# The same instructions in another order on TensorE, ACT and DVE

**Profiler page.** One profiled execution on the slowest core, in us unless ns is written; L12 is line 12 of the kernel. 1 busy time (PEld: TensorE's weight loads), 2 busy tenths in 40 slices (PEclk: granted clock), 3 DMA queues, 4 the chain that ended last, 5 costly groups with the idle time before them and its releaser, 6 DMA issues.

```text
span 49.9 us, 960 instructions
## 1 busy us (share of the span) xinstructions
PE 40.6 (81%) x296; PEld 22.6 (45%) x296; DVE 27.4 (55%) x109; ACT 25.3 (51%) x80; POOL 9.0 (18%) x27
## 2 busy tenths in 40 slices
PE   0999998999999798699999999999999957460000
PEld 0333325457786594357453545654375515330000
DVE  2000002352569579840994649089966987968730
ACT  0640004039037507997749891919375295067910
POOL 5960000000000000000000065783056600000000
PEclk9999999999999999999999999999999999999975
DMA  0589999950000000000035828568910000000211
GB/s 0 41 323 397 328 390 380 381 217 39 0 0 13 0 0 0 0 0 15 0 126 198 249 90 284 157 226 288 260 50 6 0 0 0 0 0 0 59 26 33
DMA packets 3016, 5.71 MB, mean 114 GB/s; under 512 B 996, under 2 KB 1220, under 8 KB 3012
## 3 DMA queue, kind: packets, MB, share of 16 engines
q1 hardware_dynamic: 2788, 5.40, 33.1%
q10 hardware_dynamic: 224, 0.26, 1.5%
HBM read 5.47 MB, written 0.18 MB: 113 GB/s over the span
## 4 chain that ended last, share of the span: by engine, by line
PE 74%; DVE 10%; ACT 6%; issue 5%; DVEq 0%; ACTq 0%
PE banks L689 19%; PE banks L708 18%; PE banks L585 9%; PE banks L737 7%; PE banks L619 3%; PE banks L626 3%; DVE base L484 2%; PE banks L644 2%; PE banks L665 2%; PE banks L636 2%; PE banks L731 2%; ACT hid L303 2%; DVE y L497 2%; PE banks L717 2%; ACT lnv L280 2%
## 5 line engine op out<-in xcount | busy, mean ns | idle before, releaser
L303 ACT ACTIVATE hid<-banks,w2b_sb 128x288 f32<-128x288 f32 x32 | 13.6, 498 | 6.2 <-PE banks L689 6.2
L240 POOL TENSOR_TENSOR part<-part 128x288 f32<-128x288 f32 x8 | 6.4, 795 | 29.9 <-DVE part L466 29.4
L689 PE MATMUL banks<-y1T,w_sb 64*128 64x288 f32 x64 | 10.6, 436 | 0.6 <-ACT hid L303 0.6
L708 PE MATMUL banks<-hid,w2b_sb 128*64 128x288 f32 (+1 forms) x72 | 9.8, 391 | 0.9 <-issue 0.9
L466 DVE TENSOR_TENSOR part<-banks,gb 128x288 f32<-128x288 f32 (+1 forms) x18 | 6.9, 417 | 3.1 <-DMA gb<-gates 2.6
L689 PEld LDWEIGHTS banks<-y1T,w_sb 64*128 64x128 f32 x64 | 5.4, 185 | 4.2 <-ACT hid L303 2.8
L708 PEld LDWEIGHTS banks<-hid,w2b_sb 128*64 128x64 f32 x72 | 4.3, 136 | 5.1 <-issue 3.7
L585 PE MATMUL banks<-xk,tokwb_sb 128*64 128x288 f32 x24 | 4.7, 526 | 0.0
L737 PE MATMUL banks<-zeros 128*128 128x512 bf16 x8 | 3.6, 631 | 1.2 <-DVE zeros L509 1.2
L373 DVE TENSOR_SCALAR a<-banks 128x128 f32<-128x128 f32 x1 | 0.3, 292 | 6.7 <-PE banks L593 6.7
L257 ACT ACTIVATE e_sb<-banks,nsmax 72x72 f32<-72x72 f32 x8 | 2.4, 309 | 2.9 <-DVE nsmax L390 2.9
(11 more groups left out here) (81 smaller groups left out, 48.0 us busy)
## 6 DMA issues: line engine op xcount, KB each, us to landing
xk<-x_kt SPq DMA_DIRECT2D x6, 288.0 KB, 5.2
gb<-gates SPq DMA_DIRECT2D x8, 216.0 KB, 3.9
gb<-gates SPq DMA_DIRECT2D x4, 144.0 KB, 3.0
w2b_sb<-w SPq DMA_DIRECT2D x1, 552.0 KB, 6.5
w_sb<-w SPq DMA_DIRECT2D x1, 512.0 KB, 5.6
tokwb_sb<-tokw ACTq DMA_DIRECT2D x1, 192.5 KB, 4.0
out<-fin SPq DMA_DIRECT2D x1, 72.0 KB
out<-fin SPq DMA_DIRECT2D x2, 36.0 KB
```

The lines of the kernel that those rows point to most:

```text
L240: nc.gpsimd.tensor_tensor(part[:, first, :], part[:, first, :], part[:, u, :], ALU.add).then_inc(pool_sum, 1)
L303: nc.scalar.activation(hid[:, h, e, :], p_hid[:, 2 * (p % RING) + r, :], ACT.Relu, bias=b1[:, e:e + 1]).then_inc(hid_ready, 1)
L689: mm = nc.tensor.matmul(p_hid[:, 2 * (p % RING) + r, :], w1_sb[rows, p, :], y1T[rows, h, :], start=True, stop=True)
L708: mm = nc.tensor.matmul(p_out[u % BANKS][D * r:D * (r + 1), cols], w2_sb[:, e, :], hid[:, h, e, cols], start=True, stop=True)
```

**Old kernel.**

- time, median of 3 runs: 51.55 us (51.53 to 51.59)
- profiled execution, its own time: 51.74 us
- its span in the trace: 49.9 us
- PE busy (matmul): 40.6 us (81%)
- DVE, ACT, POOL busy: 27.4, 25.3, 9.0 us
- chain that ended last: PE 74%, DVE 10%, ACT 6%, issue 5%

**Reference program.**

```python
h = patches(x) @ W.T + b                       # 16 images x 36 tokens, D = 64
q, k, v = h @ Wq.T, h @ Wk.T, h @ Wv.T
s = softmax((q @ k.T - (1 - mask) * 1e10) / 8, axis=1)
h = layernorm(h + s @ v)
vals, idx = top_k(h @ gate_w + gate_b, 2)
moe = sum over the 2 of softmax(vals) * (relu(h @ w1[idx] + b1[idx]) @ w2[idx] + b2[idx])
h = layernorm(h + layernorm(h + moe) * gamma + beta)
```

**Change tried.** Every instruction stays as it is, with its operands and semaphores; only the places of some calls in the lists of ACT, DVE and PE change. On PE, experts_in(0, 0) and (0, 1) come before attend(1), and pairs are taken more in a row; on ACT, relu(0, 0) and relu(0, 1) come before squares1(1) and gate_exp(0), and the last norms are in another order; on DVE, norm1_out(0) precedes softmax_max(1), some betas and bias sums move, and the last gates, adds and norms are in another order.

```diff
--- before.py
+++ after.py
@@ -321,21 +321,21 @@
             squares1(0)
             inverse1(0)
             exps(1)
+            relu(0, 0)
+            relu(0, 1)
+            squares1(1)
             gate_exp(0)
-            squares1(1)
-            relu(0, 0)
             inverse1(1)
-            relu(0, 1)
             relu(0, 2)
+            relu(0, 3)
             gT_copy(0)
             yT_copy(1)
-            relu(0, 3)
             relu(0, 4)
+            relu(0, 5)
             gate_exp(1)
-            relu(0, 5)
             relu(0, 6)
+            relu(0, 7)
             gT_copy(1)
-            relu(0, 7)
             relu(1, 0)
             relu(1, 1)
             relu(1, 2)
@@ -348,9 +348,9 @@
             relu(1, 7)
             squares3(0)
             squares2(1)
+            inverse2(1)
+            squares2(2)
             inverse3(0)
-            squares2(2)
-            inverse2(1)
             inverse2(2)
             squares3(1)
             squares3(2)
@@ -507,35 +507,36 @@
                                         ALU.mult).then_inc(fin_ready, 1)
 
             nc.vector.memset(zeros[:, :], 0.0).then_inc(zeros_ready, 1)
+            value_ones()
             a_copy()
+            wv_copy()
             t_copy(0)
             softmax_max(0)
-            value_ones()
-            wv_copy()
             sums_inverse(0)
             gamma_centre()
             values(0)
             t_copy(1)
             variance1(0)
             cgc_copy()
+            norm1_out(0)
             softmax_max(1)
-            norm1_out(0)
             yT_copy(0)
             sums_inverse(1)
             values(1)
             gates_top(0)
+            y1_beta(0)
             variance1(1)
             gates_out(0)
             norm1_out(1)
-            y1_beta(0)
             gates_top(1)
             bias_tokens(0)
             gates_out(1)
             gate(0)
+            bias_tokens(1)
             gate(1)
-            bias_tokens(1)
             gate(2)
             gate(3)
+            y1_beta(1)
             gate(4)
             gate(5)
             gate(6)
@@ -543,31 +544,30 @@
             add(6)
             add_pooled(0)
             add(7)
-            y1_beta(1)
             gate(8)
             gate(9)
             gate(10)
             variance(1, 0)
             gate(11)
             gate(12)
+            gate(13)
+            add(12)
             norm2_out(0)
-            add(12)
-            gate(13)
             add(13)
             gate(14)
             add_pooled(1)
             gate(15)
             add(14)
+            add(15)
             gate(16)
-            add(15)
             gate(17)
             add(16)
             add(17)
+            variance(1, 1)
             variance(2, 0)
-            variance(1, 1)
             variance(1, 2)
+            norm2_out(1)
             norm3_out(0)
-            norm2_out(1)
             norm2_out(2)
             variance(2, 1)
             variance(2, 2)
@@ -758,34 +758,34 @@
             values_and_residual(1)
             y1_transpose(0)
             logits(0)
-            attend(1)
             experts_in(0, 0)
             experts_in(0, 1)
+            attend(1)
             experts_in(0, 2)
+            experts_in(0, 3)
             experts_out(0)
+            experts_out(1)
             gates_transpose(0)
             y1_transpose(1)
-            experts_in(0, 3)
+            experts_in(0, 4)
             logits(1)
-            experts_in(0, 4)
+            experts_in(0, 5)
             experts_bias(0)
-            experts_out(1)
-            experts_in(0, 5)
             experts_in(0, 6)
+            experts_in(0, 7)
             experts_out(2)
             gates_transpose(1)
-            experts_in(0, 7)
             experts_in(1, 0)
             experts_bias(1)
+            experts_in(1, 1)
+            experts_in(1, 2)
             experts_out(3)
             experts_out(4)
-            experts_in(1, 1)
-            experts_in(1, 2)
             experts_out(5)
             experts_out(6)
-            experts_out(7)
             experts_in(1, 3)
             experts_in(1, 4)
+            experts_out(7)
             experts_out(8)
             experts_out(9)
             experts_out(10)
```

**After the run.** New time over old: 1.0108, so slower.

The new order is slower: 52.04 us (median of 10 runs, 51.88 to 52.37) against 51.59 us for the old one in the same comparison, ratio 1.0108, 95% interval 1.0077 to 1.0138. That is some 0.56 us. Some executions of these kernels run longer at a lower granted clock (up to 57.9 us); the ratios leave them out, and the one profile taken in such an execution, that of the kernel with the new tail alone (granted clock 0.50 to 0.52 of full speed from 20 to 33 us), is read only behind that stretch.

What follows compares the result with a forecast made beforehand. TensorE was taken to bound the kernel nearly everywhere before the tail, and a chain of short DVE, ACT and PE steps after 40 us. Sum: 51.55 - 0.05 + 0.2 = 51.70 us, range 51.25 to 52.15.

Steps and rivals of the forecast that it cites:

- Slower, 51.70 us, by the tail alone: Whole kernel: 0.05 us won ahead of the tail, 0.2 us lost in it; chance of slower 0.50.
- Up to experts_out(10) I get 0 to 0.1 us gained: From the start to experts_out(10): TensorE's gain less its waits for g and y1d leaves 0 to 0.1 us won.
- The late gates stay hidden: At experts_out(3): first fetched gates land near 29.05 instead of 27.85 us, but it starts only at about 30.1.
- The gain at the first ReLU, 0.57 us: First expert pairs: attend(1) fills TensorE's idle gap, up to 0.57 us won; waits of 0.15 and 0.35 us take most back.
- The tail, 0.2 us: DVE's last adds: add(14) and add(15) side by side push later gates, adds and combine(2) back by about 0.2 us.
- The forecast's word on the final norms: Final norms in the tail: the new order puts norm3_out(0) ahead of norm2_out(2) and saves nothing there.
- The runner-up, 51.2 us with the 0.57 us kept: Whole kernel: late y1d hidden, 0.57 us stays won, tail takes back 0.2, about 51.2 us; chance of faster 0.28.

**Why the prediction was right on the direction and wrong on where the time goes.**

The main cause: in the new order TensorE waits twice where it did not wait in the old one. Two second layers that stood ahead of the first layers of half 1's pairs 1 and 2 now stand behind them, so experts_in(1, 2) waits for a ReLU; and the gates of half 0 come 1.07 us later (first used at 28.92 instead of 27.85 us), so a second layer waits for them. In the stretch from the end of half 1's bias matmuls to the end of experts_out(10) this costs 0.30 us (6.97 against 6.67 us), 0.14 us is lost ahead of it, and the tail (from the end of experts_in(1, 7) to the last scaling) adds 0.16.

- **Slower, 51.70 us, by the tail alone.** The direction was right. The measured ratio is 1.0108, some 0.56 us, where the forecast had 0.15 (0.2 lost in the tail, 0.05 won ahead of it). The tail was only about a quarter of the loss; that the rest, which the forecast had as a small gain, was a loss too and so left the direction right was luck.
- **"Up to experts_out(10) I get 0 to 0.1 us gained."** This step failed: 0.44 us is lost there. The forecast counted TensorE's waits for the first half's gates and for the first norm's output of half 1 (y1d), and left out its waits for ReLU. The hidden values have a ring of two pairs, so experts_in of a pair waits for the ReLU of the pair two before it, and only other TensorE work between them hides that. Between experts_in(1, 0) and (1, 2) the old order has the bias matmuls, two second layers (1.12 us) and experts_in(1, 1); the new one takes the second layers away from there, and the eight matmuls of experts_in(1, 1) and (1, 2) take 1.42 instead of 1.17 us. With only the new order of these calls on TensorE put into the old kernel, the stretch grew from 6.67 to 7.03 us.
- **The late gates stay hidden.** They did for the second layer that was named, experts_out(3), but not for a later one: experts_out(5) needs the third gate, and the fetch of that lands only for a start at 31.12 us, where in the old kernel the third gate starts at 29.97 and waits for no fetch. The 16 second-layer matmuls around experts_out(5) took 2.29 us, and 2.09 where the gates were early. Why the gates are late was foreseen: their exponential on ACT, at 18.66 us in the old order, stands behind the first two pairs' ReLUs and starts at 20.39 us (no run moved these alone). The sizes were near: half 0's gates were forecast to be ready at about 22.3 us and were at 22.09, the start of their copy for 23.4 against 22.97, the first fetched gate for 29.05 against 28.92.
- **The gain at the first ReLU, 0.57 us, mostly given back to the waits for the gates and y1d (0.15 and 0.35 us).** These waits were shorter: TensorE stood idle about 0.05 us ahead of gates_transpose(0) and 0.10 ahead of y1_transpose(1). At the end of y1_transpose(1) the new order was still about 0.3 us ahead: it stood 0.86 us later, but had less left to do up to half 1's bias matmuls, by 1.16 us in the old chain (experts_out(1) 0.64, and 0.52 that experts_in(0, 7) takes there, 1.21 less 0.69). Behind that about 0.45 us was lost, so that it started the bias matmuls 0.15 us late: about 0.26 us to a wait for the ReLU ahead of experts_in(0, 7), again with no second layer between it and the pair two before it, and 0.16 us to half 1's gates. Neither was in the forecast.
- **The two limits stand side by side.** With the order behind the bias matmuls put back the gates hold TensorE, and the stretch is 6.90 us; with the order ahead of them put back the ReLU holds it, 7.02 us. With both put back it is 6.67 us, and the ratio to the old kernel falls to 1.0028 (0.9987 to 1.0069). So neither is "the" cause: counted from the same point, putting back the one brings back 0.07 us ahead of the tail and the other 0.14, of the 0.50 us that both bring. The 0.07 us is no more than what a stretch held by gates differs by from trace to trace (6.97 and 7.08 us for the same order).
- **The tail, 0.2 us.** Right in mechanism and near in size: 7.65 against 7.49 us. In the old kernel with the two neighbours add(15) and gate(16) exchanged, and nothing else, it took 7.70 us. The dependent add starts 0.4 us behind the first, where an independent gate starts after 0.22. The forecast's word on the final norms was a misreading: norm3_out(0) stands ahead of norm2_out(2) in both orders, and what changes is that norm2_out(1) now precedes it. The Trainium skill, "VectorE: DVE Perf Modes", in its section on the TRN2 errata, gives (N + 151)/0.96 ns for an fp32 addition of two tensors, measured there at 512 and 2048 columns, which for 144 columns makes an estimate of 307 ns; the trace agrees, with 0.30 to 0.31 us for one add.
- **The runner-up, 51.2 us with the 0.57 us kept.** It would have needed the gates and the ReLU both off TensorE's path; the trace shows both on it.

**What to carry to other kernels.**

With a ring of two buffers, an order of calls on the producer is only as good as what stands between a call and the one two before it: count that work against the consumer's time plus its hand-over, and don't take all fillers at the first gap. Work that starts a long chain on other engines (here the router's gates, through DVE, ACT and a trip to DRAM) should keep its place in front when other work is moved forward. When putting back one part of a change brings nothing back, put back two: two limits side by side hide each other.

**What the runs showed that was not expected.**

- Taking matmuls of one layer in longer rows is worth something by itself: eight second layers took 4.18 us in two rows of four, and 4.34 us in rows of two, three and three.
- Exchanging two neighbouring DVE instructions that together take about 0.5 us made the tail 0.21 us longer (7.70 against 7.49 us).
- The ratios of the kernels with one part put back had intervals of 1.1 to 1.7%, so their traces had to decide. For stretches in which TensorE waits for no transfer these agree within 0.02 us (6.67 us in three kernels, 7.02 and 7.03 in two; the tail 7.49 to 7.50 in three and 7.65 to 7.66 in four); where late gates hold TensorE the same order took 6.97 us in one trace and 7.08 in another.
